# Activations resident and moving, weight tiles stationary and quantised with outputs on partitions

## The edit

Now a tile of 128 inputs x 128 outputs of the weight is stationary and 512 tokens move. All activations are resident: 16 tiles of 128 tokens, split into `xh` and `xl`, in 4 chunks of 512 tokens. A weight block is 128 outputs x 1024 inputs with the outputs on partitions. Scales are then one number for each partition and group, and a pick writes a code that has already been multiplied by the scale, from a table in PSUM; the lowest scaled code is laid down by GpSimd. After the picks come one sum with the low-rank term in PSUM and one with the identity. TensorE then transposes the block, four tiles to a bank; ScalarE casts the high part and VectorE subtracts for the low part. A block and a chunk make a cell of 24 matmuls with two PSUM banks in turn. The output has outputs on partitions, so VectorE turns it in 32x32 blocks into `osb`, and it is stored in pieces of 64 outputs (256 bytes), two blocks together. The 16 token tiles are turned, cast and subtracted while blocks 0 and 1 are quantised, with two transfer buffers and two transposed buffers (in `osb`).

The core of the diff, by engine (the removed lines are in the code above):

```diff
+        xh = sb("xh", [P, KT, NX * P], F32R)
+        xl = sb("xl", [P, KT, NX * P], F32R)
+        wh = sb("wh", [P, 2, KT, P], F32R)
+        wl = sb("wl", [P, 2, KT, P], F32R)
+    ot = out.rearrange("a b o -> (a b) o").rearrange("(c t b) (q m e) -> c m q b t e", c=NC, b=Q, q=NA, e=PAIR * Q)
...
+            def turn_weight(j, h):                        # TensorE
+                pe.wait_ge(s_sum, 2 * j + h + 1)
+                if h == j // KH:
+                    pe.wait_ge(s_diag, j + 1)
+                if 2 * j + h >= 1:
+                    pe.wait_ge(s_wl, 2 * j + h)
+                for k in range(KH):
+                    last = nc.tensor.transpose(acc[:, BANK_W, P * k:P * (k + 1)], v[:, j % 2, P * (KH * h + k):P * (KH * h + k + 1)], ident[:, :])
+                last.then_inc(s_wT, 1)
+            def cell_half(j, c, h):
+                n = NC * j + c
+                if h == 0 and n >= 2:
+                    pe.wait_ge(s_evac, n - 1)
+                if h == 0 and j == 0:
+                    pe.wait_ge(s_xl, XC * (c + 1))
+                if c == 0:
+                    pe.wait_ge(s_wl, 2 * j + h + 1)
+                for k in range(KH * h, KH * (h + 1)):
+                    toks = slice(N * c, N * (c + 1))
+                    nc.tensor.matmul(acc[:, n % 2, :], wh[:, j % 2, k, :], xh[:, k, toks], start=k == 0, stop=False)
+                    nc.tensor.matmul(acc[:, n % 2, :], wh[:, j % 2, k, :], xl[:, k, toks], start=False, stop=False)
+                    last = nc.tensor.matmul(acc[:, n % 2, :], wl[:, j % 2, k, :], xh[:, k, toks], start=False,
+                                            stop=k == KT - 1)
...
+            turn_weight(0, 0)
+            for j in range(NJ):
+                for c in range(NC):
+                    if c == NC - 1 and j + 1 < NJ:
+                        turn_weight(j + 1, 0)
+                    cell_half(j, c, 0)
+                    if j == 0 and c == 0:
+                        turn_weight(0, 1)
+                    if c == NC - 1 and j + 1 < NJ:
+                        turn_weight(j + 1, 1)
+                    cell_half(j, c, 1)
+                    if c == 0 and j + 2 < NJ:
+                        low_rank(j + 2)
...
+            for k in range(TH):                           # ScalarE, block 1
+                mask(1, k)
+                x_hi(8 + k)
+            x_hi(NX - 1)
...
+            for k in range(TH):                           # VectorE, block 1
+                for h in range(2):
+                    pick(1, k, h)
+                x_turn(8 + k)
+                if k == 3:
+                    evacuate(0, 0)
+                if k == 5:
+                    evacuate(0, 1)
+            for h in range(2):
+                finish(1, h)
+            x_turn(NX - 1)
+            evacuate(0, 2)
+            for j in range(1, NJ):
+                if j + 1 < NJ:
+                    for h in range(2):
+                        add_low_rank(j + 1, h)
+                for h in range(2):
+                    w_lo(j, h)
+                evacuate(j - 1, NC - 1)
+                if j + 1 < NJ:
+                    for k in range(TH):
+                        for h in range(2):
+                            pick(j + 1, k, h)
+                        if k in (2, 5):
+                            evacuate(j, 0 if k == 2 else 1)
+                    for h in range(2):
+                        finish(j + 1, h)
+                    evacuate(j, 2)
...
+            def x_turn(n):
+                dve.wait_ge(s_x[n % 2], 16 * NA * (n // 2 + 1))
+                if n >= 2:
+                    dve.wait_ge(s_xl, n - 1)
+                nc.vector.transpose(xT(n), xraw[:, n % 2, :, :].rearrange("p t (k d) -> p k t d", d=Q)
+                                    ).then_inc(s_xT, 1)
```

More of the change, by code:

```diff
@@ L50, in cond_residual_kernel @@
     KT = I // P
[L51 to L56, removed]
-    NJ = O // P
-    JB = 4
[L59 to L80, removed]
+    NJ = O // P
+    XC = 4
+    NC = NX // XC
+    N = XC * P
+    TB = N // Q
+    KH = KT // 2
+    JB = 4
+    PAIR = 2
+    BANK_D, BANK_W, BANK_C = 2, 6, 7
+    HALVES = TH * 2
+    xt = x.rearrange("a b i -> (a b) i").rearrange("(n t b) (a j) -> n a b t j", t=NA, b=Q, a=NA)
+    wt = weight.rearrange("(q j b) i -> j q b i", q=NA, b=Q)
+    bt = lora_b.rearrange("(q j b) r -> q b j r", q=NA, b=Q)
+    st = scale_log.rearrange("(q j b) g u -> q b j (g u)", q=NA, b=Q)
+    ot = out.rearrange("a b o -> (a b) o").rearrange("(c t b) (q m e) -> c m q b t e", c=NC, b=Q, q=NA, e=PAIR * Q)
     ctx = ExitStack()
@@ L146, in cond_residual_kernel @@
         s_w = [sem(f"weight_loaded{n}") for n in range(2)]
[L147 to L152, removed]
@@ L170, in low_rank_copied @@
[L170 to L190, removed]
@@ L192, in effective @@
[L192 to L215, removed]
+        s_x = [sem(f"x_loaded{n}") for n in range(2)]
+        s_zero, s_const = sem("ident_zeroed"), sem("ident_ready")
+        s_exp, s_thr = sem("exp_step"), sem("threshold_step")
+        s_scale, s_s0, s_codes, s_nthr = sem("scales_ready"), sem("lowest_scaled"), sem("codes_scaled"), sem("thresholds_ready")
@@ new lines, in cond_residual_kernel, with half, four, turned @@
+        s_xT, s_xh, s_xl = sem("x_transposed"), sem("xh_ready"), sem("xl_ready")
+        s_main, s_evac = sem("cell_summed"), sem("cell_turned")
+        s_out = [sem(f"chunk_stored{c}") for c in range(NC)]
+        def half(buf, h):
+            return buf.rearrange("p (a h d) -> p a h d", a=NA, h=2)[:, :, h, :]
+        def four(buf):
+            return buf.rearrange("p (a d) -> p a d", a=NA)
+        def turned(buf):
+            return buf.rearrange("p (a k d) -> p a k d", a=NA, d=Q)
+        def natural(buf, h):
+            return buf.rearrange("p (a h k d) -> p a h k d", a=NA, h=2, d=Q)[:, :, h, :, :]
@@ new lines, in v_half, with xT, picks_before, masks_before @@
+        def v_half(j, h):
+            return v[:, j % 2, KH * P * h:KH * P * (h + 1)].rearrange("p (k a d) -> p a k d", k=KH, a=NA)
+        def xT(n):
+            return osb[:, 2 + n % 2, :, :].rearrange("p t e -> p (t e)")
+        def picks_before(j, k, h):
+            if j == 0:
+                return TH * h + k + 1
+            return HALVES * j + 2 * k + h + 1
+        def masks_before(j, k, h=0):
+            if j == 0:
+                return TH * h + k + 1
+            return HALVES + TH * (j - 1) + k + 1
@@ L232, in _, with load_w, load_x @@
-            sp.dma_start(loraB, lora_b.rearrange("(p j) r -> p j r", p=P)).then_inc(s_b, 16)
+            def load_w(j):
+                if j == 1:
+                    sp.wait_ge(s_b2, 1)
+                if j >= 2:
+                    sp.wait_ge(s_mask, masks_before(j - 2, TH - 1, 1))
+                for q in range(NA):
+                    sp.dma_start(un[Q * q:Q * (q + 1), j % 2, :], wt[j, q]).then_inc(s_w[j % 2], 16)
+            def load_x(n):
+                if n >= 2:
+                    sp.wait_ge(s_xT, n - 1)
+                for a in range(NA):
+                    sp.dma_start(xraw[Q * a:Q * (a + 1), n % 2, :, :], xt[n, a]).then_inc(s_x[n % 2], 16)
@@ L233, in _, with store @@
+            def store(j, c):
+                sp.wait_ge(s_evac, NC * j + c + 1)
+                for q in range(NA):
+                    sp.dma_start(ot[c, j // PAIR, q], osb[Q * q:Q * (q + 1), c, :, :]).then_inc(s_out[c], 16)
+            for q in range(NA):
+                sp.dma_start(braw[Q * q:Q * (q + 1), :, :], bt[q]).then_inc(s_b, 16)
             for n in range(2):
-                sp.dma_start(loraA[R * n:R * (n + 1), :], lora_a).then_inc(s_a, 16)
+                sp.dma_start(araw[R * n:R * (n + 1), :], lora_a).then_inc(s_a, 16)
@@ L260, in _ @@
-            begin(0)
-            for t in range(RING, RING + X_MASKS):
-                load_x(sp, t, x_in[t], s_xm[t - RING])
+            for n in range(4):
+                load_x(n)
             load_w(1)
-            load_next_x(4)
-            load_next_x(5)
+            for n in range(4, 10):
+                load_x(n)
             load_w(2)
-            begin(1)
-            begin(2)
-            load_w(3)
-            load_next_x(6)
-            load_next_x(7)
-            for p in range(4, NP):
-                load_w(p)
-                begin(p - 1)
@@ L276, in _ @@
-            for t in range(PHASE1):
-                sp.wait_ge(s_evac, t + 1)
-                n = t % len(half_bufs)
-                sp.dma_start(ot[t, 0], half_bufs[n]).then_inc(s_out[n] if n < NH else s_half_out, 16)
-            begin(NP - 1)
-            with sp.Fori(0, PHASE1 // 2) as i:
-                for j in range(2):
-                    sp.wait_ge(s_evac, 2 * i + j + PHASE1 + 1)
-                    sp.dma_start(ot[2 * i + j, 1], out_sb[:, j, :]).then_inc(s_out[j], 16)
-            with sp.Fori(PHASE1, NT) as t:
-                for h in range(NH):
-                    sp.wait_ge(s_evac, NH * t + h + 1)
```

(223 more changed lines are left out.)

403 lines of the change are left out of this document (98 added, 305 removed).

## The program it belongs to

```python
lora_delta = lora_B @ lora_A * (LORA_ALPHA / LORA_RANK)      # 1024x64 @ 64x1024
cb = codebook / jnp.clip(jnp.max(jnp.abs(codebook)), 1e-08)  # 8 codes
scale = jnp.exp(scale_log)                                   # (O, I // 128, 1)
normalized = (weight + lora_delta).reshape(O, I // GROUP, GROUP) / scale
thresholds = (cb[:-1] + cb[1:]) * 0.5
idx = jnp.searchsorted(thresholds, normalized, side='left')
quantized = cb[idx]
w_eff = (quantized * scale).reshape(O, I) + lora_delta       # straight-through terms left out
out = x + x @ w_eff.T                                        # x is (8, 256, 1024), fp32
```

## The kernel as it stood

| | |
|---|---|
| time, median of 3 runs | 247.88 us (247.58 to 248.15) |
| the profiled execution | 248.39 us, span 246.3 us |
| TensorE matmul busy | 207.3 us (84%), 824 matmuls |
| VectorE busy | 146.4 us (59%) |
| ScalarE busy | 106.4 us (43%) |
| GpSimd busy | 128.2 us (52%) |
| chain that ended last | PE 57%, POOL 26%, issue 6%, DVE 4%, ACT 4% |
| first of the 768 products starts at | 47.76 us of the span |
| a low-rank pair (L319, L320) between two products | the products start at 57.16 and 58.14 us, else 0.23 us apart |
| GpSimd subtraction for one token tile (L780) | mean 2.471 us |
| packets under 512 B | 19792 of 40537 |

### Its profile

How to read it: one execution, slowest core, us unless ns; L and a number is a source line. 1 busy time by engine, 2 the same in 40 slices (tenths; PEclk the granted TensorE clock), 3 DMA queues, 4 the chain that set the end, 5 groups by cost and what they waited for, 6 DMA issues and landing times.

```text
span 246.3 us, 2731 instructions
## 1 busy us (share of the span) xinstructions
PE 207.3 (84%) x824; PEld 156.6 (64%) x824; DVE 146.4 (59%) x220; ACT 106.4 (43%) x125; POOL 128.2 (52%) x98
## 2 busy tenths in 40 slices
PE   0485232699989897799899999999999999999994
PEld 0332010376747574487688888888888888888883
DVE  3969999999899999999963421213222121213111
ACT  2529979885979799969320110101010110101000
POOL 6308999999899999998512303123030312303000
PEclk9999999999999999999999999999999999999999
DMA  5999997323332332430006524224142413111111
GB/s 124 214 241 220 201 244 168 85 85 87 89 85 85 87 86 85 170 88 0 0 25 229 181 79 128 79 92 126 44 128 79 133 60 110 44 43 43 54 74 43
DMA packets 40537, 26.10 MB, mean 106 GB/s; under 512 B 19792, under 2 KB 36176, under 8 KB 40528
## 3 DMA queue, kind: packets, MB, share of 16 engines
q1 hardware_dynamic: 35920, 21.80, 34.1%
q10 hardware_dynamic: 4608, 4.20, 5.9%
HBM read 13.41 MB, written 8.39 MB: 88 GB/s over the span
## 4 chain that ended last, share of the span: by engine, by line
PE 57%; POOL 26%; issue 6%; DVE 4%; ACT 4%; DMA 1%; SPq 0%; POOLq 0%; ACTq 0%
PE acc L353 18%; PE acc L354 18%; PE acc L355 18%; POOL quant L201 6%; POOL quant L199 6%; POOL wl L214 5%; POOL xl L780 4%; POOL quant L208 3%; POOL norm L776 2%; ACT masks L462 2%; PE acc L320 1%; DMA cb<-in_condB_codebook_dram 1%; PE acc L319 1%; DVE delta L575 1%; DVE loraBlo L617 1%
## 5 line engine op out<-in xcount | busy, mean ns | idle before, releaser
L353 PE MATMUL acc<-wh,xh 128*128 128x512 f32 x256 | 102.8, 402 | 6.3 <-POOL wl L214 3.6
L354 PE MATMUL acc<-wl,xh 128*128 128x512 f32 x256 | 100.7, 393 | 0.0
L355 PE MATMUL acc<-wh,xl 128*128 128x512 f32 x256 | 100.6, 393 | 0.0
L678 DVE COPY_PREDICATED quant<-masks,acc 128x512 f32<-128x512 int32 x112 | 72.5, 741 | 2.0 <-ACT masks L462 1.6
L780 POOL TENSOR_TENSOR xl<-xT,xh 128x1024 fp32r<-128x1024 f32 x12 | 29.7, 2471 | 81.2 <-ACT xh L446 81.2
L720 DVE COPY out_sb<-acc 128x512 f32<-128x512 f32 (+1 forms) x26 | 18.0, 691 | 88.9 <-PE acc L355 84.4
L462 ACT ACTIVATE masks<-norm,nthr 128x1024 f32<-128x1024 f32 x56 | 62.2, 1148 | 3.0 <-POOL norm L776 1.6
L353 PEld LDWEIGHTS acc<-wh,xh 128*128 128x128 f32 x256 | 48.7, 190 | 22.0 <-POOL wl L214 5.4
L355 PEld LDWEIGHTS acc<-wh,xl 128*128 128x128 f32 x256 | 48.7, 190 | 10.3
L354 PEld LDWEIGHTS acc<-wl,xh 128*128 128x128 f32 x256 | 48.8, 191 | 9.6
L446 ACT CAST xh<-xT 128x1024 fp32r<-128x1024 f32 x12 | 12.6, 1049 | 89.1 <-DVE xT L634 86.3
(11 more groups left out here) (67 smaller groups left out, 96.6 us busy)
## 6 DMA issues: line engine op xcount, KB each, us to landing
out_dram<-out_sb SPq DMA_DIRECT2D x30, 256.0 KB, 2.0
wraw<-in_L_cond_weight_dram SPq DMA_DIRECT2D x32, 128.0 KB, 3.2
quant<-lowest SPq DMA_DIRECT2D x8, 512.0 KB, 3.7
xraw<-in_x_dram ACTq DMA_DIRECT2D x32, 128.0 KB, 2.7
xraw<-in_x_dram SPq DMA_DIRECT2D x24, 128.0 KB, 4.2
masks<-in_x_dram SPq DMA_DIRECT2D x8, 128.0 KB, 4.7
norm<-in_L_cond_lora_A_dram SPq DMA_DIRECT2D x2, 256.0 KB, 4.7
out_dram<-xT SPq DMA_DIRECT2D x2, 256.0 KB, 2.0
```

Source lines behind the costliest of these rows:

```text
L353: nc.tensor.matmul(acc[:, bank, :], hi, wh[:, q, :], start=first, stop=False)
L354: nc.tensor.matmul(acc[:, bank, :], hi, wl[:, q, :], start=False, stop=False)
L355: return nc.tensor.matmul(acc[:, bank, :], lo, wh[:, q, :], start=False, stop=last)
L678: nc.vector.copy_predicated(quant[:, p % CODES, c, :], masks[:, (TH * p + k) % MASKS, c, :].bitcast(I32), acc[:, BANK_C, k + 1:k + 2].to_b ...
```

## Timing with the edit

The edit cost 9.0% of the run time.

The kernel after takes 270.0 us (median, 269.42 to 270.67) against 247.73 us of the kernel before: a ratio of 1.090, 95% interval 1.0864 to 1.0936. It is slower by 22.3 us. The profiled execution took 269.63 us, span 267.8 us.

The account below looks back on a forecast made before the run. The prediction took the sixteenth token tile as the gate, at 85 us; then 158 for cells, 8 low rank, about 9 transposes, 2.5 restart and 5 tail gave a 267 us span, predicted time 268 us, range 258 to 277.

Parts of the forecast that it names:

- The gate: First block's fourth token chunk: it needs all sixteen activation tiles, so it starts only near 85 us and sets the end.
- The lockstep: Second weight block: ScalarE's masks and casts alternate with VectorE's picks and turns, 4.85 us a round, seven rounds to 81 us.
- The prologue: Start-up before the first block's picks: put at 19 us, with products able to begin near 31 us.
- The 28 us for the first block's picks and eight turns: First weight block after the prologue: 14 picks and eight turns take 28 us, to about 47 us.
- TensorE's share behind the gate: TensorE after the fourth chunk starts: cells 158 us, low rank 8, transposes about 9, restart 2.5.
- 158 us for 29 cells: TensorE behind the gate: 29 cells of 24 products, 5.44 us each, take 158 us.
- the low-rank products: TensorE behind the gate: ten pairs between the other products, 0.75 us a pair, 8 us in the sum.
- thirteen groups of transposes: TensorE behind the gate: thirteen groups of four weight transposes add about 9 us.
- the restart at half pace: TensorE's first products after its wait leave at 0.43 against 0.23 us each, costing 2.5 us.
- The tail: End of the kernel: last turn and four store transfers, 5 us.
- The strongest way to be faster: Lockstep dissolves, GpSimd alone paces activations to 66 us, transposes and low rank cost 8 together: 239 us; faster given 0.06.
- the later blocks' weights stay hidden: Later weight blocks: VectorE needs about 18 us against TensorE's 24, so weight preparation should not delay products.

## Looking back

### Why the prediction was right

The main cause of the slowdown: the fourth chunk of tokens for the first block of weights cannot begin before all sixteen token tiles are turned (VectorE), cast (ScalarE) and subtracted (GpSimd), and TensorE has no other work then. It began at 88.18 us with 72 of 768 products done. With eight of the sixteen tiles left out, and all TensorE work kept, the kernel took 246.48 us against 270.0, slightly less than the 247.7 us of the kernel before. That run shows the cause and its whole size, 23.5 us.

- **The gate was named.** The prediction said that the start of this chunk, called the gate here, would set the end, near 85 us. It was 88.2.
- **The lockstep was right, its round a little too long.** It said that in the second block ScalarE would write a mask only after a cast, and VectorE turn the cast's tile only after the picks, so that turn, cast, mask and picks follow each other: 4.85 us a round with hand-overs. Measured: 4.64 us, the mean of six rounds. The prediction's four steps add up to 4.74, and it added 0.1 for hand-overs. They cost less than nothing together. The next instruction of the same engine starts some 0.1 us before the row of the one ahead ends (cast at 63.40 for 1.05 us, mask at 64.35; picks at 65.53 for 1.33 us, turn at 66.75), and a hand-over to another engine adds only 0.03 to 0.04 us (mask at 64.35 for 1.15 us, picks at 65.53; turn at 62.13 for 1.23 us, cast at 63.40). With the masks written one ahead alone, the round fell to 2.82 us and the kernel to 259.74 us. So the lockstep is at least 10.3 us of the loss, as the loads then set the round; with casts and masks moved in the first block as well, which shortened its waits, it is 12.2 (257.77 us). The remaining 11 of the 23.5 us came back only with tiles left out. An estimate from these rows says why a gate stays: sixteen tiles at 2.82 us are 45 us, and 72 products at 0.23 us are 16. How far more transfer buffers would shrink it, no run shows.
- **The prologue was mis-sized.** It was put at 19 us to the first pick; that pick began at 21.9, and the first product, put near 31 us, at 34.8. The largest part is one VectorE multiply of 512 elements that took 2.76 us beside a running GpSimd subtraction, as told in the last section; a multiply of the same shape in the kernel before took 0.69 (line 199 there). The 28 us for the first block's picks and eight turns held: the second block's first mask began 28.5 us after the first pick.
- **TensorE's share behind the gate was right in kind, 3 us too large in size.** The terms were 158 us for 29 cells (of 24 products each), 8 for the low-rank products, 9 for thirteen groups of transposes and 2.5 for the restart at half pace, 177.5 in all. From 88.2 to the last cell's copy at 262.6 are 174.4 us. The low rank is 1.70 us for each of five blocks, 8.5; with those products left out in six blocks the kernel took 260.62 us, 9.4 less, of which the trace shows these 8.5. Two groups of transposes add 0.95 us to a cell, not 1.4, so thirteen are 6.2. The restart cost 1.7: from 88.18 to 91.90 us nine products left, 3.72 us where nine at 0.23 us take 2.0. The tail was put at 5 us and took 5.2.
- **The sum came out at 267 us of span, measured 267.8,** because a gate 3 us later and a rest 3 us shorter cancel. The time was forecast at 268 us and measured at 270.0. The accuracy of the total is partly luck; the range of 258 to 277 us is what the steps supported.
- **The strongest way to be faster did not occur,** in either of its parts. It had the lockstep dissolve, GpSimd alone pace the tiles to a gate at 66 us, and transposes and low-rank products cost 8 us together; they cost 14.7. Even with the masks ahead in both blocks the tiles did not come at GpSimd's pace but waited for their loads, 0.85 and 2.05 us, and the gate opened at 75.1 us and not at 66. GpSimd was not the limit of the kernel after: with its subtraction halved a round stayed at 4.61 us.

That the later blocks' weights stay hidden was right too: TensorE had no wait behind 88.2 us, with VectorE busy 15.7 us of a 24.4 us block, where about 18 were forecast.

On the restart: after 10.5 us without a product, TensorE's first products left 0.43 us apart until the granted clock rose, and 0.23 us after. Windows of the kernel after, as above:

```profile
71.65:74.35 2.70, 2.70 (x7) 2.12 (x8) 0.95 (x1) 1.71 (x2) 0.59 (x1) 0.50 0.17 50
74.35:80.00 5.65, 4.33 (x19) 3.27 (x17) 3.66 (x5) 2.49 (x3) 3.40 (x2) 0.99 0.47 142
```

The granted clock was 0.50 in the first, which is 1.2 of 2.4 GHz, and 0.99 in the second. The Trainium skill, page "TensorE: Matmul & The Clock Gate", section "Wait — 56ns, not 53.3ns?", gives 426.7 ns from start to start for 512 columns at 1.2 GHz, and 215.7 ns at 2.4 GHz. The trace agrees with the first. Here a product at full clock takes 226.7 ns (5.44 us for 24), and that measurement decides for this kernel.

### What to carry to other kernels

When all of one operand is made resident, ask which product is the first to need its last piece, and count the products that can run until then; a bound for TensorE's total says nothing about that front. Where two engines feed each other in turn within one program order, add the steps up as a circle: if each engine's next instruction stands behind the one that waits for the other, nothing overlaps, and both show idle time although together they are the limit. Moving one instruction ahead of that wait costs nothing and took 10 us off here. The next limit was close behind it: the loads into two buffers set the new round of 2.82 us, where VectorE alone went from turn to turn in 2.34 us. A round that comes out as forecast does not show that the forecast engine sets it; look at what the waits name.

### What the hardware showed unexpectedly

VectorE's multiply of two operands in SBUF waited for a running GpSimd subtraction. The timeline of the kernel after, and behind it the same stretch with the subtraction halved:

```profile
17.32 2.36 POOL L547 TENSOR_TENSOR xl<-osb,xh 128x1024 fp32r<-128x1024 f32 x1 [2.73 <-ACT xh L267]
17.47 2.76 DVE L471 TENSOR_TENSOR un<-un,rscale 128x512 f32<-128x512 f32 x1
```

```profile
16.80 1.26 POOL L547 TENSOR_TENSOR xl<-osb,xh 128x512 fp32r<-128x512 f32 x1 [2.73 <-ACT xh L267]
16.95 1.67 DVE L471 TENSOR_TENSOR un<-un,rscale 128x512 f32<-128x512 f32 x1
```

In both the multiply ends 0.55 us after the subtraction ends (19.68 and 20.23; 18.06 and 18.62), however long that was. The Trainium skill, page "SBUF — State Buffer", section "SBUF: two separate sides", calls the port pair that VectorE with two SBUF inputs and a GpSimd instruction that reads SBUF share an exclusive lock, held for a whole instruction. The trace agrees: with the subtraction 1.10 us shorter the multiply was 1.09 us shorter. VectorE's turns have one input and its picks a mask in SBUF beside a table in PSUM; they kept 1.25 and 1.33 us beside a running subtraction (the turn at 26.49 us lies inside the one from 25.70 to 28.07, the picks at 65.53 us inside the one from 64.52 to 66.87). Here the delay stood ahead of the first pick, on the path.
